# Routing each token's row to pages of its eight experts, and multiplying 160 tiles of 512 slots

### Which function is being tuned?

```python
h = layernorm(x1) * (1 + cb) + sb
aff = sigmoid(h @ Wr + br)
top_v, top_i = top_k(aff, 8)
top_w = top_v / (top_v.sum(-1) + 1e-9)
w_full[t, top_i[t]] = top_w[t]
shared = (silu(h @ Wg_s + bg_s) * (h @ Wu_s + bu_s)) @ Wd_s + bd_s
down[e] = (silu(h @ Wg[e] + bg[e]) * (h @ Wu[e] + bu[e])) @ Wd[e] + bd[e]
out = x1 + gb * (shared + sum_e w_full[:, e] * down[e])
```

### Which lines change?

The post stage also makes each token's modulated row in token-major form (256 values, its 32 weights, its id: 292 words), ranks the tokens of each expert with matmuls against a triangle and ones, and writes the row to a slot of a page of each of its eight experts, 128 rows in one indirect DMA. A page has 512 slots, and 160 pages are provided. The sum of projection bias and residual goes from GpSimd to VectorE. Two HBM accumulators are cleared. A new stage fills the rest of the last pages with padding rows, stores and reloads a table of pages and experts, and runs 160 tiles: load 512 rows and one expert's weights, turn the rows, gate, up and down, scale by weight, add to the accumulators by indirect DMA. A last stage multiplies the shared expert, and adds biases, accumulators and residual.

```diff
-BLK = 1024
-NBLK = B * T // BLK
+BLK = 512
+TRASH = TOPK * P
+PAGE = 2 * BLK
+RW = D + E + 4
+NTILE = 160
+SPARE = TRASH + NTILE * PAGE
...
+            def clear_acc(b):
+                for k in range(2):
+                    sp.dma_start(d["acc"][k][bass.ds(b * BLK, BLK)].rearrange("(p a) n -> p (a n)", p=P),
+                                 zero[:, :]).then_inc(acc_zero, 16)
...
         @block.gpsimd
...
+            def scatter(b, u, t):
+                if t == 0:
+                    pool.wait_ge(rowed, at(b * ROWED + ROWED))
+                    pool.wait_ge(placed, at(b * PLACED + 20))
+                    pool.sem_inc(settled, 1)
+                for k in range(TOPK):
+                    nc.gpsimd.indirect_dma_start(
+                        d["rows"], bass.IndirectOffsetOnAxis(ap=idx[u][:, t, k:k + 1], axis=0),
+                        hrow[u][:, t, :], None).then_inc(scattered[u], 16)
...
+            with pool.Fori(0, B // 2 - 1) as bb:
+                for k in range(2):
+                    b, u = bb * 2 + 1 + k, 1 - k
+                    invert_spread(b + 1)
+                    for t in range(TT):
+                        scatter(b, u, t)
+                        if t == 0:
+                            confirm(1 - u, bb + 1)
...
         @block.vector
...
+            def make_rows(b, u, n):
+                dve.wait_ge(row_in[u], dma_at(2 * (n + 1)))
+                dve.wait_ge(landed, at(b - 1))
...
+                nc.vector.scalar_tensor_tensor(out=hm[:, :, :], scalar=1.0, in1=hn[:, :, :], op0=ALU.add, op1=ALU.mult,
+                                               in0=cbr[u][:, :].unsqueeze(1).to_broadcast([P, TT, D]))\
+                    .then_inc(rowed, 1)
...
+                nc.vector.tensor_tensor(hrow[u][:, :, 0:D], hm[:, :, :],
+                                        sbr[u][:, :].unsqueeze(1).to_broadcast([P, TT, D]), ALU.add).then_inc(rowed, 1)
...
-def build_experts(nc, d):
+def build_sparse(nc, d):
...
+            for e in range(E):
+                r = sp.value_load(ends[0:1, e:e + 1], min_val=TRASH, max_val=LIMIT)
+                sp.dma_start(d["rows"][bass.ds(r, BLK)].rearrange("(p a) n -> p (a n)", p=P),
+                             pad[:, :, :].rearrange("p a n -> p (a n)")).then_inc(pads_out, 16)
...
+            sp.wait_ge(table_in, 32)
+            sp.wait_ge(pads_out, 16 * (E + 1))
+
+            def load(n, j):
+                row = sp.value_load(lookup[0:1, bass.ds(n * 2, 1)], min_val=TRASH, max_val=SPARE)
+                e = sp.value_load(lookup[0:1, bass.ds(n * 2 + 1, 1)], min_val=0, max_val=E - 1)
+                sp.dma_start(xr[j][:, :, :].rearrange("p a n -> p (a n)"),
+                             d["rows"][bass.ds(row, BLK)].rearrange("(p a) n -> p (a n)", p=P)).then_inc(x_in[j], 16)
                 sp.dma_start(raw[j][:, :], d["wexp"][bass.ds(e, 1)].squeeze(0)).then_inc(w_in[j], 16)
...
         @block.gpsimd
         def _(pool):
+            def add(n, j):
+                pool.wait_ge(named, at(n + 1))
+                pool.wait_ge(scaled, at(TT * n + TT))
+                pool.sem_inc(settled, 1)
+                for t in range(TT):
+                    nc.gpsimd.indirect_dma_start(
+                        d["acc"][j % 2], bass.IndirectOffsetOnAxis(ap=ids[j][:, t:t + 1], axis=0),
+                        y[j][:, t, :], None, compute_op=ALU.add).then_inc(added[j % 2], 16)
+            def confirm(k, uses):
+                pool.wait_ge(added[k], 16 * TT * uses)
+                pool.sem_inc(landed, 1)
+            for n in range(2):
+                add(n, n)
+            with pool.Fori(0, TURNS - 1) as turn:
+                for i in range(RING):
+                    n, j = turn * RING + i + 2, (i + 2) % RING
+                    confirm(j % 2, turn * 2 + i // 2 + 1)
+                    add(n, j)
...
         @block.scalar
...
+                    round_x(n + 2, j % 2, (j + 2) % RING)
+                    gate(n + 1, (j + 1) % 2, (j + 1) % RING)
+                    round_w(n + 3, (j + 3) % RING, turn + (1 if j == 0 else 2))
+                    round_hidden(n + 1, (j + 1) % 2)
+                    act.wait_ge(picked, at(n + 1))
+                    act.wait_ge(landed, at(n - 3))
+                    for t in range(TT):
+                        act.wait_ge(summed, at(2 * n + t // 2 + 1))
+                        nc.scalar.activation(y[j][:, t, :], p_y[t // 2][:, t % 2 * D:t % 2 * D + D], ACT.Copy,
+                                             scale=weight[j][:, t:t + 1]).then_inc(scaled, 1)
...
         @block.tensor
...
+            def turn_x(n, j, uses):
+                pe.wait_ge(x_in[j], dma_at(uses))
+                for c in range(DC):
+                    pe.wait_ge(x_split, at(DC * (n - 1) + c + 1))
+                    for t in range(TT):
+                        mm = nc.tensor.transpose(p_x[c][:, t * P:(t + 1) * P], xr[j][:, t, c * P:(c + 1) * P],
+                                                 ident[:, :])
+                    mm.then_inc(turned, 1)
...
+                    turn_x(n + 2, (j + 2) % RING, turn + (1 if j < 2 else 2))
+                    gate_up(n + 1, (j + 1) % 2, (j + 1) % RING)
+                    down(n, j % 2, j)
...
+def build_final(nc, d):
...
+            def load_acc(b, u):
+                for k in range(2):
+                    sp.dma_start(acc[k][u][:, :, :], d["acc"][k][bass.ds(b * T, T)]
+                                 .rearrange("(t p) n -> p t n", p=P)).then_inc(acc_in[u], 16)
...
-        build_experts(nc, d)
+        build_sparse(nc, d)
+        build_final(nc, d)
```

More of the change, by code:

```diff
@@ L665, in _ @@
                    head_in + val_in + written[0] + written[1] + sheared[0] + sheared[1] + ctx_out)
+            for s in d["early_sems"]:
+                sp.sem_clear(s)
             sp.dma_start(ident[:, :], d["ident"]).then_inc(consts, 16)
@@ L1005, in build_post @@
         wT = sb("po_wT", [EA, T])
+        sbr = [sb(f"po_sbr{u}", [P, D]) for u in range(2)]
+        cbr = [sb(f"po_cbr{u}", [P, D]) for u in range(2)]
+        hm = sb("po_hm", [P, TT, D])
+        hrow = [sb(f"po_hrow{u}", [P, TT, RW]) for u in range(2)]
+        msk = sb("po_msk", [P, TT, E])
+        tril = sb("po_tril", [P, P])
+        ones = sb("po_ones", [P, P])
+        reach = sb("po_reach", [P, E])
+        fresh = sb("po_fresh", [P, E])
+        incl = sb("po_incl", [P, E])
+        nxt = sb("po_nxt", [P, E])
+        step = sb("po_step", [P, E])
+        moved = sb("po_moved", [P, E])
+        named = sb("po_named", [P, E])
+        inpage = sb("po_inpage", [P, TT, E])
+        jump = sb("po_jump", [P, TT, E])
+        near = sb("po_near", [P, TT, E])
+        posn = sb("po_posn", [P, TT, E])
+        same = sb("po_same", [P, 2, E])
+        hits = sb("po_hits", [P, 2, E])
+        gain = sb("po_gain", [P, 2])
+        enum = sb("po_enum", [P, E])
+        page_row = sb("po_page_row", [P, 2])
+        unit = sb("po_unit", [P, E])
+        kept = sb("po_kept", [P, TT, E])
+        best = sb("po_best", [P, TT, TOPK])
+        trash = sb("po_trash", [P, TOPK])
+        idx = [sb(f"po_idx{u}", [P, TT, TOPK], I32) for u in range(2)]
+        idf = sb("po_idf", [P, TT])
+        zero = sb("po_zero", [P, BLK * D // P])
+        fill, page, last, owner = d["fill"], d["page"], d["last"], d["owner"]
         p_c = [ps(f"po_pc{c}") for c in range(DC)]
@@ L1082, in _ @@
                     sp.wait_ge(w_out, at(b + 1))
+                    sp.sem_inc(settled, 1)
                     sp.dma_start(d["wT"][:, bass.ds(b * T, T)], wT[:, :]).then_inc(w_stored, 16)
+                    sp.wait_ge(rowed, at(b * ROWED + 2))
+                    load_rows((b + 2) % B, u)
             for s in (h_stored, w_stored):
                 sp.wait_ge(s, dma_at(B))
+            sp.wait_ge(acc_zero, dma_at(2 * (B + 1)))
+            for u in range(2):
+                sp.wait_ge(scattered[u], 16 * TT * TOPK * B // 2)
+                sp.wait_ge(row_in[u], dma_at(2 * (B // 2 + 1)))
             for u in range(2):
@@ L1107, in _, with invert_spread @@
[L1107 to L1114, removed]
+            pool.wait_ge(power_set, 7)
+            def invert_spread(b):
+                pool.wait_ge(stats, at(b * STATS + STATS))
+                pool.wait_ge(normed, at(b * TT))
+                nc.gpsimd.tensor_tensor(rstd[:, :], var[:, :], power[:, :], ALU.pow).then_inc(powered, 1)
@@ L1143, in _ @@
             nc.vector.memset(wts[:, :, :], 1.0).then_inc(wts_set, 1)
+            nc.vector.memset(ones[:, :], 1.0).then_inc(cleared, 1)
+            nc.vector.memset(zero[:, :], 0.0).then_inc(cleared, 1)
+            nc.vector.memset(fill[:, :], float(BLK)).then_inc(power_set, 1)
+            nc.vector.memset(last[:, :], float(TRASH - PAGE)).then_inc(power_set, 1)
+            nc.vector.memset(owner[:, :], 0.0).then_inc(power_set, 1)
+            nc.vector.memset(unit[:, :], 1.0).then_inc(power_set, 1)
+            for u in range(2):
```

(226 more changed lines are left out.)

552 lines of the change are left out of this document (358 added, 194 removed).

### Where does the old version spend its time?

One profiled execution on the slowest core, in us unless ns is written; L12 is line 12 of the kernel. 1 busy time (PEld: TensorE's weight loads), 2 busy tenths in 40 slices (PEclk: granted clock), 3 DMA queues, 4 the chain that ended last, 5 costly groups with the idle time before them and its releaser, 6 DMA issues. The chain is left out here.

```text
span 5577.9 us, 102181 instructions
## 1 busy us (share of the span) xinstructions
PE 5168.3 (93%) x30177; PEld 3863.7 (69%) x30177; DVE 2804.8 (50%) x5603; ACT 2655.7 (48%) x4262; POOL 1654.4 (30%) x1447
## 2 busy tenths in 40 slices
PE   5758999999999999999957699999999999999999
PEld 4645665666666666666646588888888888888888
DVE  3644444444444444444447555555555555555555
ACT  0425666566566666666611144344444443444343
POOL 0014343344344333433412222222222222222222
PEclk7988999999999999999966699999999999999999
DMA  4788999999999999999943333333333333333333
GB/s 119 262 282 255 276 278 281 279 276 279 277 279 279 274 281 276 277 275 277 278 138 109 128 116 105 124 105 120 106 122 111 119 111 118 109 123 109 124 101 112
DMA packets 782782, 1069.71 MB, mean 192 GB/s; under 512 B 60100, under 2 KB 636901, under 8 KB 782622
## 3 DMA queue, kind: packets, MB, share of 16 engines
q1 hardware_dynamic: 782574, 1069.14, 62.7%
q10 hardware_dynamic: 176, 0.20, 0.0%
HBM read 680.38 MB, written 388.73 MB: 192 GB/s over the span
## 5 line engine op out<-in xcount | busy, mean ns | idle before, releaser
L847 DVE CUSTOM_DVE_ANT_0 at_scores<-at_bS,at_CS 128x512 f32<-128x512 f32 x1030 | 712.3, 692 | 1217.8 <-PE at_bS L906 1215.3
L803 ACT ACTIVATE at_probs<-at_scores,at_negmax 128x512 f32<-128x512 f32 x1030 | 744.1, 722 | 871.9 <-DVE at_negmax L847 867.7
L1417 POOL TENSOR_TENSOR ex_wlo<-ex_raw,ex_whi 128x768 fp32r<-128x768 f32 x266 | 494.3, 1859 | 1685.0 <-ACT ex_whi L1444 1685.0
L1460 ACT ACTIVATE ex_hidhi<-ex_hid 128x512 fp32r<-128x512 f32 x528 | 333.9, 632 | 1075.2 <-DVE ex_hid L1481 1041.7
L1475 DVE SCALAR_TENSOR_TENSOR ex_gated<-ex_pu,ex_raw,ex_silu 128x512 f32<-128x512 f32 x528 | 396.4, 751 | 716.4 <-ACT ex_silu L1456 506.9
L950 PE MATMUL at_bX<-at_probsT,at_val 128*32 128x256 f32 (+1 forms) x4096 | 650.9, 397 | 4.6 <-ACT at_probsT L811 3.4
L915 PE MATMUL at_bT<-at_ident,at_probs 128*128 128x128 f32 x4112 | 635.5, 278 | 0.0
L1521 PE MATMUL ex_po<-ex_whi,ex_hidhi 128*128 128x256 f32 x2112 | 610.2, 289 | 20.7 <-DVE ex_hidlo L1484 18.7
L776 POOL TENSOR_TENSOR at_tri_val<-at_tri,at_genC 128x384 f32<-128x384 f32 x260 | 216.8, 834 | 1389.4 <-DVE at_genC L836 1389.1
L1521 PE MATMUL ex_po<-ex_whi,ex_hidlo 128*128 128x256 f32 x2112 | 600.1, 284 | 0.0
L1521 PE MATMUL ex_po<-ex_wlo,ex_hidhi 128*128 128x256 f32 x2112 | 599.9, 284 | 0.0
(11 more groups left out here) (195 smaller groups left out, 8708.4 us busy)
## 6 DMA issues: line engine op xcount, KB each, us to landing
ex_share<-wT SPq DMA_DIRECT2D x267, 512.0 KB, 4.3
scrC<-at_genC SPq DMA_DIRECT2D x260, 512.0 KB, 4.8
scrP<-at_genP SPq DMA_DIRECT2D x260, 512.0 KB, 5.7
ex_raw<-in_wexp SPq DMA_DIRECT2D x267, 385.0 KB, 3.1
at_CS<-scrC SPq DMA_DIRECT2D x518, 160.0 KB, 3.1
at_PS<-scrP SPq DMA_DIRECT2D x518, 160.0 KB, 3.8
at_CS<-scrC SPq DMA_DIRECT2D x259, 256.0 KB, 3.5
at_PS<-scrP SPq DMA_DIRECT2D x259, 256.0 KB, 4.3
```

The lines of the kernel that those rows point to most:

```text
L803: nc.scalar.activation(probs[t % 2][:, :], scores[t % 2][:, :], ACT.Exp, bias=negmax[:, qb:qb + 1], scale=-1.0).then_inc(exped, 1)
L847: nc.vector.tensor_tensor_reduce(out=scores[t % 2][:, :], in0=b_S[t % 2][:, :], in1=CS[n % NB][:, qb, :], scale=-SCALE, scalar=BIG, op0=AL ...
L1417: nc.gpsimd.tensor_tensor(w_lo[j][:, :], raw[j][:, 0:WCOLS], w_hi[j][:, :].bitcast(F32), ALU.subtract).then_inc(w_split, 1)
```

### How fast was the old version?

| | |
|---|---|
| time, median of 3 runs | 5602.75 us (5593.47 to 5608.86) |
| the profiled execution | 5580.04 us, span 5577.9 us |
| TensorE (PE) busy | 5168.3 us, 93% |
| VectorE (DVE) busy | 2804.8 us, 50% |
| ScalarE (ACT) busy | 2655.7 us, 48% |
| GpSimd (POOL) busy | 1654.4 us, 30% |
| DMA moved | 1069.71 MB, mean 192 GB/s |
| mean granted TensorE clock | 0.939 of full speed |
| first instruction of VectorE in the post stage | at 2805.27 us |

### Faster or slower?

The edit saved 8.1% of the run time.

The kernel after the change takes 5140.81 us (median of 4 runs, 5137.45 to 5162.80) against 5598.11 us for the kernel before, run beside it; the ratio is 0.9193, 95% interval 0.9159 to 0.9227. The profiled execution has a span of 5139.2 us against 5577.9 us, 438.7 us less.

What follows compares the result with a forecast made beforehand. GpSimd was to limit the post stage, TensorE and DMA with collisions the tiles: 2805 before the post stage + 705 post stage + 90 padding and table + 1280 tiles + 210 final stage = 5090, so 5100 us, range 4780 to 5560.

Steps and rivals of the forecast that it cites:

- three terms: Parts of the predicted sum outside the tiles: post stage 705 us, padding and table 90 us, final stage 210 us.
- the tiles: New tile stage: 160 tiles at 8 us each, 1280 us of the predicted sum.
- The step that GpSimd becomes the limit: Post stage: 32 indirect scatters a batch at an estimated 1.3 us, 42 us, 44 with the rest; 705 us in all.
- collisions between them: Tile stage: allowance for TensorE and DMA work colliding, with which a tile was taken as 8 us.
- TensorE's term: Tile stage: 4.5 us for a unit plus 2.2 us for eight transposes of about 0.28 us, 6.7 us a tile.
- The DMA term: Tile stage: 0.99 MB in and 1.05 MB more for the adds, 6.1 us a tile at 335 GB/s.
- Padding and table: Between post and tile stages: padding writes 20 MB (60 to 70 us) and the table makes a round trip, 90 us.
- final stage: Last stage, after the tiles: moves 2.75 MB a batch, about 13 us each, 210 us.
- The way to slower: Both indirect-transfer stages: 2.2 us an issue, 1150 us post stage, 10 us a tile, 5855 us in all; slower 0.19.

### Why was the prediction right?

It forecast 5100 us in a range of 4780 to 5560, faster, and 5141 us was measured. It had GpSimd set the post stage (layernorm, router and the writing of rows to pages), and that is what came. What sets a tile it had wrong, and that the tile's price came out is luck. In its sum of 5090 us three terms were too small by 86 us together and the tiles too large by 37.

**The main cause.** The change takes 352 of 528 expert units (one expert on 512 tokens) away, worth 1588 us, and gives 1150 us of that back. Of these, 890 go to the two stages in which GpSimd issues 1152 indirect transfers one behind another, at 1.26 us for a write and 1.86 us for an add, the same for rows of 64 bytes as for rows of about 1 KB. A unit before cost 2383 / 528 = 4.51 us (3195 to 5578 us), so 352 units are 1588 us. Of the 1588, 521 us go back in the tiles (1243 / 160 = 7.77 us each instead of 4.51), 369 in the post stage (390 to 759 us), 164 in the last stage (236 us for the shared expert's 16 units instead of 72) and 96 in padding and table: 1588 - 1150 = 438 us, the 438.7 us between the two spans.

That GpSimd sets the tile is shown by its trace, where its work and its waits of about 0.3 us before each add fill the stage, and by three runs. With the adds cut to 64 bytes a row the tile stage kept 1214 of its 1244 us. With 156 of the 160 tiles' weight loads left out it kept 1225 us. With plain writes in place of adds, the same number of transfers, it took 900 us, and the kernel 4791 us: 345 of the 521 us are the price of adding instead of writing. That GpSimd sets the post stage is shown by a run with two more small scatters for each 128 tokens: the stage took 166 us longer for 128 transfers.

**Post stage, predicted 705 us, measured 759 us.** The step that GpSimd becomes the limit with 42 to 44 us for a batch of 512 tokens was right: from the first to the last of its 512 scatters 677.7 us pass, 42.4 us for each of 16 batches, and the 1.3 us for a scatter, estimated from the smallest GpSimd instruction at 1.02 us, met 0.96 + 0.30 us. What was missing is the lead-in: the first scatter starts only at 2884.9 us, 80 us after the 2805 us at which the prediction lets the stage begin, because constants, the first batch's loads and its whole chain up to the indices lie ahead of it. That term was left at nothing.

**A tile, predicted 8 us, measured 7.77 us: right in size, wrong in its reason.** The prediction had TensorE at 6.7 us, DMA at 6.1 us and collisions between them; GpSimd's four adds got no price of their own. TensorE's term was too large: the eight transposes that turn a tile's rows take 1.03 us together (in the run with plain writes), not 2.2. The prediction priced each by the mean duration in the profile before, 278 ns, which counts overlaps twice; the same line's busy time, 635.5 us for 4112 transposes, gives 0.155 us each, 1.2 us for eight. GpSimd's was missing: an accumulating transfer holds GpSimd for 1.55 us where a plain one holds it for 0.96, so four with their gaps are 7.4 us, and the stretched ones make 7.8. Two errors stood against each other, and their balance is luck. The DMA term was closer (a share of 0.91 of 7.77 us is 7.1 us) but the DMA engines were busy without being the limit.

**Padding and table, 90 us predicted and 96 measured; final stage, 210 and 236.** The first is 33 stores of 584 KB behind the last scatter, then the round trip of the table, then the first tile's chain. The second stores a batch every 13.0 us on average once it goes, as predicted, but the first store goes out only at 4934 us, 31 us after the stage began: here, too, the lead-in had no term.

**The way to slower** that the prediction named wanted 2.2 us for every indirect issue and 10 us a tile. An add came near it with 1.86 us and a scatter did not. By estimate, with all 1152 transfers at the price of an add the post stage would be 512 x 0.6 = 307 us longer, and the kernel still a little faster than before.

The Trainium skill, in "Perfetto Trace Analysis", section "DMA Instruction — SWDGE (GPSIMD)", says that the profile ends such an instruction when its descriptors have been generated, not when the data has moved. The runs agree: an add's median was 1.554 us with 512 KB a tile and with 32 KB. The Trainium skill's page "DMA: Bandwidth & Descriptors", section "Anatomy of one DMA — SWDGE (gpsimd) path", calls descriptor generation a small part of a transfer's fixed cost. For a single transfer no run here tests that; for 1152 in a row the 0.96 or 1.55 us of each, one behind another, are what set the two stages.

### What carries over to other kernels?

Price indirect transfers on GpSimd by their count and form (write or add) and not by their bytes: here 1.26 us for each 128-row write and 1.86 us for each 128-row add, in series, as the floor of a stage built on them. Give each stage's lead-in, from its start to its first result, a term of its own. Where work is spared by routing, multiply those prices by the number of transfers before the matmuls spared are counted as a gain. A DMA share of 0.91 is no proof of a DMA limit: cut the bytes alone and see whether the stage moves.

### What did the runs show of the hardware that was not expected?

An indirect add takes 1.6 times as long to issue as an indirect write of the same rows (1.554 against 0.963 us, medians of 640), and neither changed between rows of 64 bytes and of about 1 KB. In the DMA engines it is also dearer. Between 3800 and 4400 us the adds took 51.5% of the engines for 40.41 MB, and plain writes 24.2% for 56.37 MB, so 3.0 times as much for a byte. The queue with the plain writes (packets, MB, share):

```profile
q0 software_dynamic: 20630, 56.37, 24.2%
```

This goes with the size of the packets: 51.5% of 16 engines for 600 us over 44373 packets is 0.11 us each, and 24.2% over 20630 packets is 0.11 us too, but an add's packet carried 0.9 KB on average and a write's 2.7 KB. Whether the adds were dearer for the smaller packets or for the addition itself, no run separates.

A queue's share is no fixed price for its bytes: with the weight loads gone the adds' share went from 51.5% to 58.3% for 41.16 MB, 2% more bytes. The loads' own share per byte hardly moved there (40.0% for 76.49 MB, 23.8% for 46.66 MB).

TensorE's mean granted clock was 0.89 in the tile stage, where TensorE was busy for 0.76 of the time, and 0.98 with plain writes, where it was busy for 0.93.

VectorE's normalising instruction in the post stage got shorter, though nobody touched it. Groups by line from 2800 to 3600 us, first of the kernel before, then of the kernel after (count, busy us, mean ns, idle before):

```profile
L1209 DVE TENSOR_SCALAR po_hn<-po_x,po_mv,po_rstd 128x256 f32<-128x256 f32 x64 | 57.4, 956 | 0.0
L1103 POOL TENSOR_TENSOR po_base<-po_xt,po_bias 128x1024 f32<-128x1024 f32 x17 | 41.1, 2415 | 2.6 <-POOL po_bias L1100 2.5
```

```profile
L1347 DVE TENSOR_SCALAR po_hn<-po_x,po_mv,po_rstd 128x256 f32<-128x256 f32 x64 | 23.2, 426 | 177.6 <-POOL po_rstd L1179 177.6
L1301 DVE TENSOR_TENSOR po_base<-po_xt,po_bias 128x1024 f32<-128x1024 f32 x17 | 21.0, 1233 | 0.6
```

It took 956 ns while GpSimd made the base sum behind the same reciprocal, and 426 ns with that sum on VectorE, where the sum takes 1.23 instead of 2.42 us. That the two engines were in each other's way is the likely reason, but no run here separates it. It paid nothing, since VectorE waits 177.6 us for the reciprocal that now stands in GpSimd's queue among the scatters.
